# Attention scores of two heads in half-height matmuls on two double PSUM slots, with narrow and wide steps in turn

## What was changed

The keys lie without padding, head 0 on partitions 0 to 63 and head 1 on 64 to 127, and a score matmul contracts over the 64 rows of its head; the matmuls of the two heads are issued in turn, column half by column half, into different banks, and one semaphore step stands for both heads. The key blocks are taken in the order 0, 4, 1, 5, 2, 6, 7, 3. The four PSUM tiles form two double slots, used alternately by steps; a wide block (0 to 3) takes both tiles of a slot, a narrow one (4 to 7) half of it, both heads in one tile, and the tile that step 1 leaves over takes the queries after it and the keys after step 3. Narrow blocks have one sign and one zero instruction for both heads; both heads of the narrowest, 7, are compared without a sign, and both of the widest, 0, now have a sign. VectorE alone copies the keys. Before the step of block 6 two more 512-column matmuls over 128 rows write to its slot and are overwritten. VectorE's wait for the exponential moves from ahead of the zero instruction to behind it, except in the first blocks of a pair.

```diff
@@ -67,24 +67,41 @@
 INPUT_AT, FIRST_VALUES_AT = 8, 12
 BLOCKS = 2 * SB
 
-QUERY_AT, QUERY_TAKEN_AT, KEY_AT, KEY_TAKEN_AT = (3, 4), 3, (7, 8), 8
-SIGNED = [n for n in range(BLOCKS) if n not in (0, 15)]
+ORDER = (0, 4, 1, 5, 2, 6, 7, 3)
+STEPS = (0, 1, 2, 3, 4, 5, 5, 6)
+FREED_AT = (-2, 0, 2, 4, 6, 8, 8, 10)
+WIDE = SB // 2
+UNSIGNED = 7
+QUERY_AT, KEY_AT, QUERY_TAKEN_AT, KEY_TAKEN_AT = 1, 3, 3, 7
+WARM_AT = (5,)
 SCORE_CREDIT = 5
 MASK_SLOTS = 4
 
 
-def score_slot(n):
-
-    if n < SB:
-        return (0, 1, 3)[n % 3], 0
-    return (3, 0, 1)[(n - SB) // 2 % 3], n % 2 * 512
-
-
-def slot_before(n):
-
-    if n < SB:
-        return n - 3 if n >= 3 else (-5, -3, -1)[n]
-    return n - 6 if n >= SB + 6 else SB - 3 + (n - SB) // 2
+def pairs_of(odd, step):
+
+    return (0, 1) if (odd + step) % 2 == 0 else (2, 3)
+
+
+def score_slot(v, h, odd):
+
+    mine = pairs_of(odd, STEPS[v])
+    if ORDER[v] < WIDE:
+        return mine[h], 0
+    return mine[ORDER[v] == SB - 1], h * 512
+
+
+def projected(odd):
+
+    return pairs_of(odd, STEPS[QUERY_AT])[1]
+
+
+def signs_before(v, h=0):
+
+    return sum(2 if i < WIDE else 1 for i in ORDER[:v] if i != UNSIGNED) + h
+
+
+SIGNS = signs_before(SB)
 
 
 def build(nc, x, wq, wk, wvd, wvu, fq, fb, k1, k2, w_up, w_down, out):
@@ -125,7 +142,7 @@
         wqk = sb("wqk", [P, 2, NC, P], where=first)
         qT = sb("qT", [P, 2, S], where=first)
 
-        kz = gates[:, :, :].rearrange("p f t -> p (f t)")[:, 0:4 * S].rearrange("p (o h s) -> p o h s", o=2, h=2)
+        kT = gates[:, :, :].rearrange("p f t -> p (f t)")[:, 0:2 * S].rearrange("p (o s) -> p o s", o=2)
         on_diag = sb("on_diag", [P, MASK_SLOTS, P], where=first)
         sign = sb("sign", [P, MASK_SLOTS, S], BF16, where=first)
         masked = sb("masked", [P, MASK_SLOTS, S], where=first)
...
@@ -369,46 +385,46 @@
 
             def take_queries(it, odd):
                 act.wait_ge(proj_ready, it * 2 + 1)
-                nc.scalar.mul(qT[:, odd, :], pair[2][:, :], -float(D) ** -0.5).then_inc(q_taken, 1)
-
-            def take_keys(it, odd):
-                act.wait_ge(proj_ready, it * 2 + 2)
-                act.wait_ge(keys_zeroed, 1)
-                nc.scalar.copy(kz[D:P, odd, 1, :], pair[2][D:P, :]).then_inc(k_taken[1], 1)
+                nc.scalar.mul(qT[:, odd, :], pair[projected(1 - odd)][:, :], -float(D) ** -0.5).then_inc(q_taken, 1)
 
             def attend(p, last):
                 for b in range(B):
                     it, odd = p * B + b, b % 2
 
                     def signs(n):
-                        if n not in SIGNED:
+                        v, h = n // 2, n % 2
+                        i = ORDER[v]
+                        w = S - i * P
+                        if i == UNSIGNED or (i >= WIDE and h):
                             return
-                        w = S - n // 2 * P
-                        act.wait_ge(scores_ready, it * BLOCKS + n + 1)
-
-                        act.wait_ge(masked_ready, it * BLOCKS + n - 3 + SCORE_CREDIT)
-                        k, c = score_slot(n)
-                        nc.scalar.activation(sign[:, n % MASK_SLOTS, 0:w], pair[k][:, c:c + w], ACT.Sign).then_inc(signs_ready, 1)
-
+                        act.wait_ge(scores_ready, it * SB + v + 1)
+
+                        act.wait_ge(masked_ready, it * BLOCKS + n - 3 + (i >= WIDE) + SCORE_CREDIT)
+                        k, c = score_slot(v, h, odd)
+                        if i < WIDE:
+                            nc.scalar.activation(sign[:, n % MASK_SLOTS, 0:w], pair[k][:, c:c + w], ACT.Sign
+                                                 ).then_inc(signs_ready, 1)
+                        else:
+                            nc.scalar.activation(sign[:, n % MASK_SLOTS:n % MASK_SLOTS + 2, 0:w],
+                                                 pair[k][:, :].rearrange("p (h c) -> p h c", h=2)[:, :, 0:w], ACT.Sign
+                                                 ).then_inc(signs_ready, 1)
 
                     act.wait_ge(stats_kept[odd], (p * (B // 2) + b // 2) * 3)
                     signs(0)
                     for n in range(BLOCKS):
-                        i, h = n // 2, n % 2
+                        i, h = ORDER[n // 2], n % 2
                         w = S - i * P
-                        signs(n + 1)
+                        if n + 1 < BLOCKS:
+                            signs(n + 1)
                         act.wait_ge(masked_ready, it * BLOCKS + n + 1 + SCORE_CREDIT)
                         nc.scalar.activation(masked[:, n % MASK_SLOTS, 0:w], masked[:, n % MASK_SLOTS, 0:w], ACT.Exp,
                                              bias=low_now[:, odd, i, h:h + 1], scale=-1.0,
                                              accum_out=sum_now[:, odd, i, h:h + 1]).then_inc(exp_done, 1)
                         if n == QUERY_TAKEN_AT and not (last and b == B - 1):
                             take_queries(it + 1, 1 - odd)
-                        if n == KEY_TAKEN_AT and not (last and b == B - 1):
-                            take_keys(it + 1, 1 - odd)
 
             act.sem_inc(exp_done, MASK_SLOTS)
             take_queries(0, 0)
-            take_keys(0, 0)
             with act.Fori(0, PAIRS - 1) as p:
                 attend(p, False)
             attend(PAIRS - 1, True)
@@ -549,7 +565,7 @@
             dve.wait_ge(xnT_ready, NT // 4)
             def take_keys(it, odd):
                 dve.wait_ge(proj_ready, it * 2 + 2)
-                nc.vector.tensor_copy(kz[0:D, odd, 0, :], pair[2][0:D, :]).then_inc(k_taken[0], 1)
+                nc.vector.tensor_copy(kT[:, odd, :], pair[projected(1 - odd)][:, :]).then_inc(k_taken, 1)
 
             def keep_diagonal(n, odd):
 
@@ -557,7 +573,7 @@
                 nc.vector.tensor_tensor_reduce(
                     out=on_diag[:, n % MASK_SLOTS, :], in0=masked[:, n % MASK_SLOTS, 0:P], in1=ident[:, :],
                     scale=1.0, scalar=0.0, op0=ALU.mult, op1=ALU.add,
-                    accum_out=diag_now[:, odd, n // 2, n % 2:n % 2 + 1]).then_inc(diag_done, 1)
+                    accum_out=diag_now[:, odd, ORDER[n // 2], n % 2:n % 2 + 1]).then_inc(diag_done, 1)
 
             def attend(p, last):
                 for b in range(B):
@@ -565,26 +581,38 @@
 
                     dve.wait_ge(stats_kept[odd], (p * (B // 2) + b // 2) * 3)
                     for n in range(BLOCKS):
-                        i, h = n // 2, n % 2
+                        v, h = n // 2, n % 2
+                        i = ORDER[v]
                         w = S - i * P
                         at = it * BLOCKS + n
 
-                        dve.wait_ge(exp_done, at + 1)
-                        k, c = score_slot(n)
-                        zeros = sign[:, n % MASK_SLOTS, 0:w]
-                        if n in SIGNED:
-                            dve.wait_ge(signs_ready, it * len(SIGNED) + SIGNED.index(n) + 1)
-                            nc.vector.tensor_scalar(zeros, zeros, 0.0, BIG, ALU.is_equal, ALU.mult)
+                        k, c = score_slot(v, h, odd)
+                        slot = n % MASK_SLOTS
+                        if b == 0 and n in (0, 1, 2):
+                            dve.wait_ge(exp_done, at + (1, 1, 2)[n])
+                        if i < WIDE:
+                            dve.wait_ge(signs_ready, it * SIGNS + signs_before(v, h) + 1)
+                            nc.vector.tensor_scalar(sign[:, slot, 0:w], sign[:, slot, 0:w], 0.0, BIG, ALU.is_equal, ALU.mult)
+                        elif h == 0 and i != UNSIGNED:
+                            dve.wait_ge(signs_ready, it * SIGNS + signs_before(v) + 1)
+                            nc.vector.tensor_scalar(sign[:, slot:slot + 2, 0:w], sign[:, slot:slot + 2, 0:w], 0.0, BIG,
+                                                    ALU.is_equal, ALU.mult)
+                        elif h == 0:
+                            dve.wait_ge(scores_ready, it * SB + v + 1)
+                            nc.vector.tensor_scalar(sign[:, slot:slot + 2, 0:w],
+                                                    pair[k][:, :].rearrange("p (h c) -> p h c", h=2)[:, :, 0:w], 0.0, BIG,
+                                                    ALU.is_equal, ALU.mult)
+                        if n >= MASK_SLOTS or b > 0:
+                            dve.wait_ge(exp_done, at + 1)
+                            if n >= MASK_SLOTS:
+                                keep_diagonal(n - MASK_SLOTS, odd)
+                            else:
+                                keep_diagonal(n - MASK_SLOTS + BLOCKS, 1 - odd)
+                            dve.drain()
                         else:
-                            dve.wait_ge(scores_ready, at + 1)
-                            nc.vector.tensor_scalar(zeros, pair[k][:, c:c + w], 0.0, BIG, ALU.is_equal, ALU.mult)
-                        if n >= MASK_SLOTS:
-                            keep_diagonal(n - MASK_SLOTS, odd)
-                        elif b > 0:
```

(62 more changed lines are left out.)

## The program it belongs to

```python
xn = layernorm(x)                              # x: 4 x 1024 x 256
# attention, 16 heads of 64
Q = einsum('bse,ned->nbsd', xn, WQ);  K = einsum('bse,ned->nbsd', xn, WK)
scores = einsum('nbsd,nbSd->nbsS', K, Q) / sqrt(64)
scores = triu(scores)
scores = where(scores == 0, finfo(float32).min, scores)
attn = softmax(scores, axis=-1)                # only its diagonal is used below
v_down = einsum('nbss,nbsd->nbsd', attn, einsum('bse,ned->nbsd', xn, WV_down))
s = xn + mean(einsum('nbsd,nde->nbse', v_down, WV_up), axis=0)
g = silu(expert_ffn(xn))                       # top-10 of 64 x 64 keys for 8 heads, expert rows of W_down, W_up
return x + s * g
```

## Baseline

| | |
|---|---|
| time, median of 3 | 2956.78 us (2955.59 to 2959.34) |
| profiled execution | 2960.49 us, span 2958.7 us |
| PE busy | 2439.5 us (82% of the span) |
| DVE busy | 2492.0 us (84%) |
| ACT busy | 1385.2 us (47%) |
| mean granted clock of TensorE | 0.923 |

### Profiler output for the unedited kernel

The page is one execution under the profiler, slowest core; times in us unless marked ns, Lnnn a source line. Parts: engine busy times, 40 slices in busy tenths (PEclk is TensorE's granted clock), DMA queues, the critical chain, the costliest instruction groups (busy, mean ns, idle before and its releaser), DMA issues.

```text
span 2958.7 us, 54135 instructions
## 1 busy us (share of the span) xinstructions
PE 2439.5 (82%) x16608; PEld 1700.5 (57%) x16608; DVE 2492.0 (84%) x10934; ACT 1385.2 (47%) x2359; POOL 246.0 (8%) x254
## 2 busy tenths in 40 slices
PE   5989889899989338888888888888888888888879
PEld 3444444344444237666676776666667767666667
DVE  4777778778777799999899999998999999989982
ACT  3878778788788322332423423324234133232331
POOL 0000000000000011010110110101101101011010
PEclk9999999999999759889898998898989988989979
DMA  5000000000010000000000000000000000000000
GB/s 153 5 1 4 1 5 4 1 4 4 1 61 1 4 1 1 9 8 2 9 1 9 9 2 9 8 2 9 1 9 9 2 9 8 2 9 2 7 8 4
DMA packets 36414, 29.65 MB, mean 10 GB/s; under 512 B 22256, under 2 KB 35568, under 8 KB 35824
## 3 DMA queue, kind: packets, MB, share of 16 engines
q1 hardware_dynamic: 36080, 25.73, 2.8%
HBM read 21.53 MB, written 4.19 MB: 9 GB/s over the span
## 4 chain that ended last, share of the span: by engine, by line
PE 43%; DVE 40%; issue 8%; ACT 4%; DVEq 3%; DMA 1%; SPq 0%; ACTq 0%; POOL 0%; POOLq 0%
PE pair L891 11%; PE pair L970 8%; PE pair L872 8%; PE pair L982 7%; DVE hot_p L751 6%; DVE hot_w L755 5%; DVE sc L643 3%; DVE best_at L647 3%; DVE chunks L804 3%; PE pair L1016 3%; DVE best_at L641 2%; DVE hot_f L749 2%; DVE best L645 2%; PE pair L957 2%; DVEq L585 2%
## 5 line engine op out<-in xcount | busy, mean ns | idle before, releaser
L891 PE MATMUL pair<-qT,gates 128*128 128x512 f32 (+3 forms) x1536 | 612.7, 526 | 103.6 <-DVE low_now L586 102.0
L982 PE MATMUL pair<-wup_sb,chunks 128*128 128x256 f32 x2048 | 511.4, 394 | 130.7 <-DVE chunks L804 95.6
L458 ACT ACTIVATE chunks<-pair 128x512 f32<-128x512 f32 x256 | 153.1, 598 | 965.8 <-PE pair L970 965.6
L982 PEld LDWEIGHTS pair<-wup_sb,chunks 128*128 128x128 f32 x2048 | 389.0, 195 | 242.6 <-DVE chunks L804 131.3
L970 PE MATMUL pair<-xnT,wdT 128*128 (+1 forms) x2048 | 489.0, 382 | 0.0
L891 PEld LDWEIGHTS pair<-qT,gates 128*128 128x128 f32 x1536 | 252.4, 196 | 357.0 <-issue 191.5
L586 DVE CUSTOM_DVE_ANT_0 masked<-pair,sign 128x512 f32<-128x512 f32 (+7 forms) x512 | 388.3, 758 | 67.4 <-issue 0.5
L401 ACT ACTIVATE masked<-masked,low_now 128x512 f32<-128x512 f32 (+7 forms) x512 | 396.0, 773 | 82.5 <-DVE low_now L586 69.8
L970 PEld LDWEIGHTS pair<-xnT,wdT 128*128 128x128 f32 x2048 | 386.7, 191 | 66.3 <-issue 17.7
L444 ACT ACTIVATE gates<-pair 128x512 f32<-128x512 f32 x256 | 270.8, 1058 | 267.6 <-PE pair L957 267.3
L957 PE MATMUL pair<-hot_w,hot_p 80*128 80x32 f16 x8192 | 253.5, 181 | 165.2 <-DVE hot_w L755 164.4
(11 more groups left out here) (115 smaller groups left out, 2817.3 us busy)
## 6 DMA issues: line engine op xcount, KB each, us to landing
gates<-in_L_attn_inputs_dram SPq DMA_DIRECT2D x4, 1024.0 KB, 9.5
wup_sb<-in_L_ffn_W_down_dram SPq DMA_DIRECT2D x1, 4096.0 KB, 18.5
wup_sb<-in_L_ffn_W_up_dram SPq DMA_DIRECT2D x1, 4096.0 KB, 12.3
x_in<-in_L_attn_inputs_dram SPq DMA_DIRECT2D x16, 256.0 KB, 2.8
out_dram<-y SPq DMA_DIRECT2D x16, 256.0 KB, 2.2
wvu_sb<-in_L_attn_WV_up_dram SPq DMA_DIRECT2D x1, 1024.0 KB, 18.9
wvd_sb<-in_L_attn_WV_down_dram SPq DMA_DIRECT2D x2, 512.0 KB, 18.9
wqk<-in_L_attn_WQ_dram SPq DMA_DIRECT2D x16, 64.0 KB, 2.2
```

What stands on the lines that cost most here:

```text
L891: last = nc.tensor.matmul(pair[k][:, c + at:c + at + m], kz[:, odd, h, i * P:(i + 1) * P], qT[:, odd, i * P + at:i * P + at + m], start=Tr ...
L982: last = nc.tensor.matmul(pair[3][:, j * 512:j * 512 + E], gated[:, s % 2, f % UNIT, j * P:(j + 1) * P], wup_sb[:, f, :], start=(f == 0), ...
```

## Forecast, written ahead of the run

VectorE (23 us with gaps) and ScalarE (about 23.5) bound attention's turn; with loop's turn and waits 25.2 us, against about 29. Saved: 32 x 3.8 = 122 us, giving 2835 us, 2790 to 2915 in 8 of 10 cases.

## Timing with the edit

New time over old: 0.9962, so close to no change.

| | before | after |
|---|---|---|
| time, median | 2955.74 us | 2943.05 us |
| ratio to before, 95% interval | | 0.9962 [0.9953, 0.9971] |
| span of the profiled execution | 2958.7 us | 2943.9 us |
| attention ends (start of the last instruction that writes `attn`) | 996.8 us | 985.6 us |

Each median is of 20 executions. The change gives 0.4%, about a tenth of what was forecast, and most of it lies in attention: 11.2 of the 14.8 us between the two profiled executions. Attention's first zero instruction starts 2.9 us earlier (65.4 against 68.3 us; no tile is filled with zeros any more), and its turns are a little shorter on average.

A forecast was written before the change was run, and what follows sets the result against it.

The forecast's parts named there:

- The overlap of the two heads' matmuls: Attention's scores: half-height matmuls of two heads run side by side, cutting scores from 15.5 to 7.7 us a turn; given 85%.
- the forecast 6.1 us: TensorE's work in an attention turn: falls from 23.4 to about 17.3 us, two added full matmuls included.
- The turn that it was taken from: Attention's mean turn before: thirty-two turns from 68 to about 988 us, about 29 us each; 3.8 us saved in each.
- a turn of 25.2 us: Attention's turn after: VectorE 23 us with gaps, ScalarE about 23.5, plus the loop's turn and waits between them.
- The last term: Attention's turn: allowance of 2.2 us for the loop's end and waits between ScalarE and VectorE.
- An added sign: Attention's wide unsigned block gets a sign: VectorE loses 0.8 us a turn, ScalarE gains 1.0 us.
- The lower clock: Emptier TensorE in attention clocks lower, as at 1000 to 1100 us (granted 0.57), taking part of the gain, not all.

## Afterwards

### Why the prediction was wrong

The main cause: the overlap came, but the turn was not TensorE's to shorten by that much. In a plain turn of attention (one that does not cross the loop's end) VectorE's work fell by 1.15 us, from 22.05 to 20.90, and its waits for ScalarE's signs rose by 1.3 us, from 3.1 to 4.4, so that the turn stayed at about 27.5 us. With the score matmuls put back to full height in the new schedule the kernel took 3001 us, 1.36% over the kernel before; with the overlap it is 0.38% under it. So the overlap, with the lower clock that it brought, is worth 1.74%, about 51 us, and at full height the new order, slots, signs and waits that came with it cost about 40 us.

- *The overlap of the two heads' matmuls.* Given 85%, and right: scores of 1024 columns for two heads took 1.92 us against 3.54 us at full height. The Trainium skill (TensorE: Matmul & The Clock Gate, Why this matters for your kernels) says that small contractions in distinct row groups run concurrently, and this trace agrees, for two groups of 64 rows in float32, with a factor of 1.84. TensorE's busy time did not fall by the forecast 6.1 us, though: in a plain turn it went from 24.9 to 23.0 us, in part because the same scores took 3.78 us where TensorE ran at half rate.
- *The turn that it was taken from.* The forecast took 3.8 us from a mean turn of 29 us. The plain turn was 27.5 us. ScalarE worked 23.5 of these and VectorE 22.05, so with their work as it was, a free TensorE could give 4.0 us at most, and only if ScalarE never waited. Most of the rest of the mean is the loop's end, and nearly all of the 9 us that attention's turns gave came from there, not from the plain turns.
- *The step that failed: a turn of 25.2 us, with 2.2 us in it for the loop's end and the waits between ScalarE and VectorE.* The forecast had VectorE at 23 us, 21 of work and 2 of gaps, ScalarE at 23.5 us, and took 25.2 us for both. VectorE's work measured 20.9 us, the short gaps between its instructions 2.2 us, and ScalarE's work 22.6 us, all near the forecast. The last term measured 5.5 us: 4.4 us of waits for signs in a plain turn, and 1.1 us by which the mean turn of 28.6 us is longer than a plain one, most of it at the loop's end. The same term was 4.5 us in the kernel before (3.1 and 1.4 us), and no number measured there gave a reason to halve it. That the double slots cause the waits is likely but not shown: by the program a double slot starts its scores only when both heads of the block two steps back are masked, and between the blocks VectorE was left waiting 0.3 to 0.6 us again and again.
- *An added sign that was counted as work and not as a wait.* The first block's first head got a sign; 0.8 us less on VectorE and 1.0 us more on ScalarE were counted. But ScalarE issued it behind the last exponential of the turn before, and VectorE stood idle for 1.9 us at the start of each plain turn. With that sign moved ahead of the exponential at three of four turn ends the kernel took 2924.9 us, a ratio of 0.9884 to the kernel before and not 0.9962: the largest single part of the lost gain that a run showed.
- *The lower clock.* The forecast let it take part of the gain, after a stretch that was 28% busy. In attention it fell with TensorE still busy 84% by the profile, from 0.97 to 0.87 granted; TensorE stood idle for about 2 us ahead of a turn's first scores, and where these were slow the granted clock was 0.50. In the change as it stands this is mostly hidden: plain turns take 27.3 to 27.6 us whether block 0's scores run at full rate (1.92 us) or half (3.7 us). It costs where a projection falls into it, 5.40 us and not 3.70 for the keys; with the queries copied one exponential earlier no projection in the turns did so, and the kernel took 2932.6 us, about 10 us less than the change as it stands. And it limits what the earlier sign gives: turns with slow first scores then took 27.0 to 27.6 us, those with fast ones 25.9 to 26.3 us. That it was the bulk of what was lost is unlikely: with the earlier sign and two more matmuls near the turn's end the granted clock in attention was back at 0.97, and the kernel still took 2924.3 us.

What stays open: no run took the order of blocks, the double slots and the merged signs apart, so which of them made the waits is not shown. The earlier sign and the earlier copy of the queries were not run together; added up they would be about 33 of the 108 us by which the forecast was too low. The two matmuls that the change adds were not run by themselves. The price of the keys' projection ahead of block 2 is not known either: issuing it one step later left TensorE idle for 4 us, slowed its next scores and took 3030 us.

### What to carry to other kernels

Before taking work off the engine with the most busy time, subtract the next engine's own work from a plain turn, not from the mean: that difference is the most that can come, and every hand-off that the new order adds comes out of it. An instruction added to an engine brings the wait for all that the program issues before it on that engine, so ask where it is issued and not only how long it takes. And when TensorE is relieved, look where its clock will fall: what was cheap there may run at half rate, as the keys' projection did here in part.

### What the runs showed of the hardware

- Two half-height float32 matmuls on different rows, issued in turn into different PSUM banks, ran 1.84 times as fast as full-height ones of the same columns (1.92 against 3.54 us for block 0, both at a granted clock of 1.00).
- TensorE's two rates show as scores of 1.99 us (granted clock 1.00) and 3.78 us (0.50) in the same place, and as projections of 3.70 and 5.40 us, the latter partly at the lower rate (0.69 granted on average). The Trainium skill (TensorE: Matmul & The Clock Gate, Part 1) gives the clock the levels 1.2 and 2.4 GHz; the factor of 1.9 between the scores agrees with that.
- More work for TensorE in one place moved the slow stretch and did not end it: with the first sign issued earlier, two added matmuls near the turn's end raised the mean granted clock between 300 and 900 us from 0.89 to 0.97 and made the first scores fast, and yet the slow projections of the keys rose from seven to thirteen.
